# Four attention layers with 64-wide heads as one unrolled flow over eight batches

## The diff under test

Layers 4, 7, 9 and 10 get a function of their own, `flow`. It is unrolled over the eight batches, with no loop and no barrier inside. The projections of batch u+1 are cut into items of one PSUM bank (for queries and keys two blocks of 256 columns, for values one of 512) and put into two slots of each attention step of batch u; the output projection is cut into two items a batch, also in slots, and those of batches 4 to 6 wait until the steps of the last batch, which have no projections to carry. Items go round three PSUM banks; their copies are dealt out as two to ScalarE and one to VectorE. Scores have one set of banks, two, in place of two sets. The sums are no longer applied behind the product: VectorE multiplies the 128x1024 exponentials of a step by their reciprocals, in SBUF, ahead of the transposes. GpSimd's spreading and the two transposes a step go. The causal layer's mask is added over 384 columns a head in place of 512.

The diff, without declarations, the norm cut into pieces (`norm_piece`), and the copies of items:

```diff
+class Flow:
...
+    def __init__(self, L):
+        self.NSU = L.H // 2
+        self.GT = B * self.NSU
+        self.items = []
+        self.at = {}
+        self.prologue = 0
+        turn = 0
+        for u in range(-1, B):
+            prep = []
+            if u < 0:
+                prep += [("hT", 0, 0), ("hT", 1, 0)]
+            if u + 1 < B:
+                prep += [("q", u + 1, c) for c in range(0, L.nch, 2)]
+                prep += [("k", u + 1, c) for c in range(0, L.nch, 2)]
+                prep += [("v", u + 1, (t, c)) for t in range(2) for c in range(0, L.NV, BANK)]
+            if 0 <= u and u + 2 < B:
+                prep += [("hT", u + 2, 0)]
+            late = []
+            if 1 <= u <= B - 4:
+                late = [("o", u - 1, q) for q in range(2)]
+            if u == B - 1:
+                late = [("o", v, q) for v in range(B - 4, B - 1) for q in range(2)]
+            slots = 2 * self.NSU
+            placed = [(x * slots // len(prep), 0, n, it) for n, (x, it) in enumerate(zip(range(len(prep)), prep))]
+            if late:
+                first = 4
+                placed += [(first + x * (slots - first) // len(late), 1, n, it)
+                           for n, (x, it) in enumerate(zip(range(len(late)), late))]
+            if prep and prep[-1][0] == "hT":
+                placed[len(prep) - 1] = (slots - 1, 0, len(prep), prep[-1])
+            placed.sort(key=lambda e: e[0:3])
+            for slot, _, _, (kind, v, c) in placed:
+                engine = "v"
+                if kind != "o":
+                    engine = "aav"[turn % 3]
+                    turn += 1
+                where = -1 if u < 0 else u * slots + slot
+                self.at.setdefault(where, []).append(len(self.items))
+                self.items.append((kind, v, c, engine))
+        self.last = []
...
+    def slot(self, g, half):
+        return self.at.get(2 * g + half, []) if g < self.GT else []
...
+    def bank(self, n):
+        return (2, 3, 7)[n % 3]
...
+def flow(k, layer):
+    nc, L = k.nc, ATTN[layer]
...
+    QT = ring(0, 2, L.NC)
+    KT = ring(2 * L.NC * S, 2, L.NC)
+    V = [k.W[:, (4 + b) * L.NC * S:(5 + b) * L.NC * S].rearrange("p (t n) -> p t n", t=2) for b in range(2)]
+    OT = ring(6 * L.NC * S, 4, L.NC)
+    def columns(qt):
+        if masked:
+            return (0, 2 * P) if qt else (2 * P, 3 * P)
+        return qt * S, (qt + 1) * S
...
+    def norm_part(dve, u, i):
+        p = u // 2
+        if u % 2:
+            return
+        if i == 0 and p == NPAIR - 1:
+            dve.wait_ge(k.copied_v, F_.copied(F_.ends("o", 1), "v"))
+        if i == 5:
+            dve.wait_ge(k.prod_ready, F_.ends(("hT",), 2 * p + 1))
+            if L.res_h:
+                dve.wait_ge(k.res_ready, p * (L.out_bias + L.res_h) + 1)
+        norm_piece(k, dve, lambda t: k.X[:, (p + 1) % NPAIR, t, :], i, 9 * p, ROOT * p)
...
+    def tensor_item(pe, n):
+        kind, u, c, engine = F_.items[n]
+        out = k.ps[:, F_.bank(n), :]
+        a = u % 2
+        if n >= 3:
+            before = F_.items[n - 3][3]
+            pe.wait_ge(k.copied_v if before == "v" else k.copied_a, F_.copied(n - 2, before))
+        if kind == "hT":
+            if u >= 2:
...
+        elif kind == "q":
+            copies(pe, F_.ends(("hT",), u))
+            for x in range(2):
+                for m in range(KD):
+                    i = nc.tensor.matmul(out[:, x * S:(x + 1) * S], wq[:, m, (c + x) * P:(c + x + 1) * P],
...
+            t, c0 = c
+            for m in range(KD):
+                i = nc.tensor.matmul(out, kv_in[0:kr, m, a * S + t * P:a * S + (t + 1) * P], wv[:, m, c0:c0 + BANK],
+                                     start=m == 0, stop=m == KD - 1)
+        else:
+            pe.wait_ge(k.o_copied, (u + 1) * NSU)
+            for m in range(L.NC):
+                i = nc.tensor.matmul(out[:, 0:D], OT[u % 4][:, m, c * P:(c + 1) * P], wo[:, m, :],
+                                     start=m == 0, stop=m == L.NC - 1)
...
+        @block.gpsimd
+        def _(pool):
+            n = 0
+            for p in range(NPAIR):
+                x = k.X[:, p, :, :]
+                if p:
+                    pool.wait_ge(k.h_ready, TT * p)
+                if L.res_h:
+                    nc.gpsimd.tensor_tensor(x, x, k.h[:], ALU.add).then_inc(k.res_ready, 1)
+                    n += 1
+                if L.out_bias:
+                    if L.res_h:
+                        pool.wait_ge(k.res_ready, n)
+                    bo = k.w(layer, "bo", A).unsqueeze(1).to_broadcast([P, TT, D])
+                    nc.gpsimd.tensor_tensor(x, x, bo, ALU.add).then_inc(k.res_ready, 1)
...
+        @block.scalar
+        def _(act):
+            for n in F_.at[-1]:
+                scalar_item(act, n)
+            for g in range(GT + 1):
+                if g:
+                    act.wait_ge(k.pT_ready, 2 * g)
+                    nc.scalar.activation(k.PT[:, (g - 1) % 2, 1, 0:used], k.ps[:, 5, 0:used],
+                                         ACT.Copy).then_inc(k.pT_copied_a, 1)
+                if g < GT:
+                    for j in range(2):
+                        act.wait_ge(k.negmax_ready, 2 * g + j + 1)
+                        for qt in range(2):
+                            m = 2 * j + qt
+                            lo, hi = columns(qt)
+                            nc.scalar.activation(probs(g, j, qt), k.ps[:, j, lo:hi], ACT.Exp,
+                                                 bias=k.nm[:, g % 16, m:m + 1],
+                                                 accum_out=k.sums[:, g % 16, m:m + 1]).then_inc(k.probs_ready, 1)
+                for n in F_.slot(g, 0):
+                    scalar_item(act, n)
+                if g:
+                    u, i = divmod(g - 1, NSU)
+                    act.wait_ge(k.av_ready, g)
+                    nc.scalar.activation(OT[u % 4][:, i, :], k.ps[:, 6, 0:S], ACT.Copy).then_inc(k.o_copied, 1)
+                for n in F_.slot(g, 1):
+                    scalar_item(act, n)
+        @block.tensor
+        def _(pe):
+            for n in F_.at[-1]:
+                tensor_item(pe, n)
+            for g in range(GT + 1):
+                if g < GT:
+                    u, i = divmod(g, NSU)
+                    a = u % 2
+                    if i == 0:
+                        copies(pe, F_.ends("qk", u))
+                    if g:
+                        pe.wait_ge(k.probs_ready, 4 * g)
+                    if masked:
+                        for j in range(2):
+                            nc.tensor.matmul(k.ps[:, j, 0:used], k.identb[:], k.triangle[:],
+                                             start=True, stop=False, skip_group_check=True)
+                    for qt in (1, 0):
+                        lo, hi = columns(qt)
+                        for j in range(2):
+                            rows = slice(j * L.dh, (j + 1) * L.dh)
+                            m = nc.tensor.matmul(k.ps[:, j, lo:hi], QT[a][rows, i, qt * P:(qt + 1) * P],
+                                                 KT[a][rows, i, 0:hi - lo], start=not masked, stop=True,
+                                                 skip_group_check=masked)
+                            if qt == 0:
+                                m.then_inc(k.scores_ready, 1)
+                if g:
+                    s = g - 1
+                    u, i = divmod(s, NSU)
+                    pe.wait_ge(k.probs_scaled, s + 1)
+                    for j in range(2):
+                        if s:
+                            pe.wait_ge(k.pT_copied_a if j else k.pT_copied_v, s)
+                        for n, (kt, qt) in enumerate(tiles):
+                            m = nc.tensor.transpose(k.ps[:, 4 + j, n * P:(n + 1) * P],
+                                                    probs(s, j, qt)[:, kt * P:(kt + 1) * P], k.ident[:])
+                        m.then_inc(k.pT_ready, 1)
+                for n in F_.slot(g, 0):
+                    tensor_item(pe, n)
+                if g:
+                    if i == 0:
+                        copies(pe, F_.ends("v", u))
+                    if s:
+                        pe.wait_ge(k.o_copied, s)
+                    pe.wait_ge(k.pT_copied_v, s + 1)
+                    pe.wait_ge(k.pT_copied_a, s + 1)
+                    for kt in range(2):
+                        q0 = P * kt if masked else 0
+                        for j in range(2):
+                            m = nc.tensor.matmul(k.ps[j * L.dh:(j + 1) * L.dh, 6, q0:S],
+                                                 V[u % 2][:, kt, (2 * i + j) * L.dh:(2 * i + j + 1) * L.dh],
+                                                 k.PT[:, s % 2, j, kt * S:(kt + 1) * S - q0],
+                                                 start=kt == 0, stop=kt == 1, skip_group_check=True)
+                    m.then_inc(k.av_ready, 1)
+                for n in F_.slot(g, 1):
+                    tensor_item(pe, n)
+            for n in F_.last:
```

(236 more changed lines are left out.)

## The program it belongs to

```python
def _L1_xattn_ref(x, context, Wq, Wk, Wv, Wo, bo):          # layer 7 is the same
    HEADS, DIM_HEAD = 16, 64                                  # layer 10: 8 heads of 64
    q, k, v = split_heads(x @ Wq), split_heads(context @ Wk), split_heads(context @ Wv)
    sim = jnp.einsum('bhid,bhjd->bhij', q, k) * 64 ** (-0.5)
    out = jnp.einsum('bhij,bhjd->bhid', jax.nn.softmax(sim, axis=-1), v)
    return merge_heads(out) @ Wo + bo

def _L3_attn_ref(x, Wq, Wk, Wv, Wo):                        # layer 9, 16 heads of 64
    scores = einsum('bqhd,bkhd->bhqk', q / 8, k) + causal_mask
    return x + einsum('bhqk,bkhd->bqhd', softmax(scores), v) @ Wo

x = x + _L1_xattn_ref(_layernorm(x), ctx_768, ...)          # layer 4
x = x + _L2_xattn_ref(_layernorm(x), ctx_768, ...)          # layer 7
x = x + _L3_attn_ref(_layernorm(x), ...)                    # layer 9
x = x + _L3_xattn_ref(_layernorm(x), ctx_768, ...)          # layer 10
```

## Baseline

| | before |
|---|---|
| time, median of 3 | 3870.96 us (3868.8 to 3872.2) |
| the profiled execution: its own time, its span | 3869.87 us, 3868.1 us |
| TensorE matmul busy | 3321.1 us, 86% |
| VectorE busy | 1724.6 us, 45% |
| ScalarE busy | 1382.7 us, 36% |
| GpSimd busy | 333.3 us, 9% |
| exponential, 128x256, mean of one | 473 ns |
| maxima of one score bank, mean of one | 684 ns |
| granted TensorE clock, mean | 0.901 |

### One profiled run, no edit

How to read it: one execution, slowest core, us unless ns; L and a number is a source line. 1 busy time by engine, 2 the same in 40 slices (tenths; PEclk the granted TensorE clock), 3 DMA queues, 4 the chain that set the end, 5 groups by cost and what they waited for, 6 DMA issues and landing times. The chain is left out here.

```text
span 3868.1 us, 49901 instructions
## 1 busy us (share of the span) xinstructions
PE 3321.1 (86%) x16800; PEld 1979.3 (51%) x16860; DVE 1724.6 (45%) x4389; ACT 1382.7 (36%) x4676; POOL 333.3 (9%) x728
## 2 busy tenths in 40 slices
PE   7998868878999988789999999899999999972994
PEld 4555544444555555455555555564555555541663
DVE  5665573354433454446545433336433444442002
ACT  4554422223433443246544433300333443420110
POOL 1000001010000000000001000000000110113003
PEclk9999985688999996579999999999999999985997
DMA  1000000000000000010000000210000000022112
GB/s 47 0 0 17 8 21 40 0 0 16 1 4 4 4 14 1 0 45 0 0 26 5 0 4 4 116 80 3 21 0 0 0 6 5 4 107 116 55 55 76
DMA packets 18571, 87.50 MB, mean 23 GB/s; under 512 B 2286, under 2 KB 10701, under 8 KB 15040
## 3 DMA queue, kind: packets, MB, share of 16 engines
q1 hardware_dynamic: 15424, 79.03, 5.4%
q0 software_dynamic: 3072, 7.50, 0.7%
HBM read 72.74 MB, written 14.68 MB: 23 GB/s over the span
## 5 line engine op out<-in xcount | busy, mean ns | idle before, releaser
L743 ACT ACTIVATE Pb<-ps,nm 128x256 f32<-128x256 f32 (+1 forms) x1664 | 724.7, 448 | 765.2 <-DVE nm L1016 665.5
L1016 DVE TENSOR_REDUCE nm<-ps 128x2 f32<-128x512 f32 (+1 forms) x896 | 523.0, 627 | 143.5 <-PE ps L832 140.4
L849 PE MATMUL ps<-ident,Pb 128*128 128x128 f32 x2944 | 475.2, 290 | 110.9 <-ACT PT L752 52.2
L849 PEld LDWEIGHTS ps<-ident,Pb 128*128 128x128 f32 x2944 | 318.8, 144 | 296.4 <-ACT Pb L743 168.6
L832 PE MATMUL ps<-work 64*128 64x256 f32 (+3 forms) x3328 | 447.5, 390 | 0.0
L889 PE MATMUL ps<-PT,work 128*64 128x256 f32 (+3 forms) x3328 | 427.3, 377 | 2.0
L795 PE MATMUL ps<-hT,arena 128*128 128x512 f32 (+1 forms) x576 | 289.4, 664 | 69.8 <-PEq L207 67.6
L832 PEld LDWEIGHTS ps<-work 64*128 64x128 f32 (+1 forms) x3328 | 271.6, 193 | 147.1 <-issue 87.3
L685 POOL COPY rexp<-rs 128x128 f32<-128x128 f32 x560 | 150.5, 297 | 2276.9 <-DVE rs L1029 2276.9
L743 ACT ACTIVATION_READ_ACCUMULATOR Pb<-ps,nm 128x1 f32 x1664 | 338.9, 204 | 0.0
L1053 DVE TENSOR_TENSOR work<-ob,ps 128x256 f32<-128x256 f32 (+1 forms) x288 | 119.1, 414 | 399.7 <-ACT ob L760 379.8
(11 more groups left out here) (245 smaller groups left out, 3467.4 us busy)
## 6 DMA issues: line engine op xcount, KB each, us to landing
work<-moe SPq DMA_DIRECT2D x10, 2048.0 KB, 27.3
arena<-moe SPq DMA_DIRECT2D x6, 2048.0 KB, 13.7
arena<-w SPq DMA_DIRECT2D x2, 4224.0 KB, 13.2
cT<-ctxT SPq DMA_DIRECT2D x16, 384.0 KB, 3.4
arena<-w SPq DMA_DIRECT2D x1, 4096.0 KB, 13.6
xb<-work SPq DMA_DIRECT2D x2, 2048.0 KB, 9.1
Pb<-xb SPq DMA_DIRECT2D x8, 512.0 KB, 4.8
arena<-w SPq DMA_DIRECT2D x2, 1282.0 KB, 5.7
```

Of the source, the lines that this page charges most:

```text
L743: nc.scalar.activation(k.Pb[:, s % 2, m, 0:keys], k.ps[:, 2 * (s % 2) + j, q * S:q * S + keys], ACT.Exp, bias=k.nm[:, s, m:m + 1], accum_o ...
L849: i = nc.tensor.transpose(k.ps[:, 4 + j, o:o + P], k.Pb[:, u % 2, 2 * j + qt, kt * P:(kt + 1) * P], k.ident[:])
L1016: nc.vector.tensor_reduce(k.nm[:, s, 2 * j:2 * j + L.nt], src, AX.X, ALU.max, negate=True).then_inc(k.negmax_ready, 1)
```

## On the chip

New time over old: 0.958, so faster.

The changed kernel takes 3709.09 us (3701.95 to 3712.42, four runs) against 3871.17 us of the kernel before; the ratio is 0.958, with a 95% interval of 0.956 to 0.960. The profiled execution took 3712.42 us, its span is 3710.4 us.

What follows compares the result with a forecast made beforehand. The prediction took TensorE to bound the four layers. About 245 us saved in their batches, less 90 us given back at the layers' ends, led to 3712 us, 8 times in 10 between 3665 and 3775.

Steps and rivals of the forecast that it cites:

- TensorE bounds these layers: Layers 4, 7, 9 and 10: TensorE limits the time, being busy 94 to 95% in layer 4 at a clock near 1.00.
- A batch needs 53.2 us: Middle batch of layers 4 and 7: TensorE's work with its transposed input takes 53.2 us, 8.5 less than before.
- The sum by layers: Four layers: 68 us saved in each of 4 and 7, 65 causal, 45 with 8 heads; 90 given back.
- prologue, drain and first steps: Ends of each of the four layers: nothing stands between their parts, giving back 20 to 25 us each, 90 us.
- The reciprocals' transposes: Each attention step on TensorE: removing the transposed reciprocals saves 0.37 us a step, 3.0 us a batch.
- The cycle through one set of score banks: Attention step: transposes, copy, exponentials, reciprocal and scaling, handovers take 5.4 us, hidden under 6.6 us except with few items.
- The way to end slower: VectorE and ScalarE queues: cycle and items add up, 8.1 us a step, 3960 us in all; chance of slower 0.05.

## Afterwards

### Why the prediction was right, and which term was mis-sized

The prediction was 3712 us with a range of 3665 to 3775; 3709.09 us was measured. Its sum for the four layers was 155 us less, and 159.3 us were measured. That the two agree to 4 us is in part luck: terms that were too high in the gain of a batch and too high in what the ends of a layer cost cancel. An item below is a part of a projection that fills one PSUM bank; two of them stand in most attention steps of the new kernel. Point by point:

- **"TensorE bounds these layers" held.** With two unused transposes of the identity added to every step of the changed kernel the four layers took 39.4 us more behind the product and 41.5 us more ahead of it. At the net pitch of those transposes, mostly 0.19 us a step behind the product and 0.23 ahead of it, 224 steps are 43 and 50 us, so most of it showed. With the scaling left out they took only 14.2 us less.
- **A batch needs 53.2 us, all of it TensorE's work: low by 2.4.** A middle batch with 16 heads takes 55.58 us. Its items were taken at the pitch of long rows of projections, 1.74 us; between the parts of a step they take 1.82 to 1.91 us, with 12 items some 1.6 us. Another 1.2 us are two waits around the step that has no item between transposes and product. Against this the transposes of a step take 0.93 us and not 1.02, some 0.6 us. So the gain on a middle batch is 6.1 us and not 8.5. Of the 8.5 the prediction gave 3.0 to the reciprocals' transposes and 5.5 to waits; with two transposes a step put back behind the product the batch took 56.99 us, so 1.4 are the transposes and 4.7 the rest, and the lower clock at a pair's start, which the prediction did not name, is in these 4.7.
- **The sum by layers: errors of opposite sign.** 68 us less 22.5 for prologue, drain and first steps made 45.5 us for each of layers 4 and 7; measured 42.4 and 38.5. Eight batches at 6.1 us are 49 us, so in layer 4 the ends of the layer gave back 6 to 7 us and not 22.5, and that made up for most of what the batches lacked. The same way it had 42.5 us for the causal layer and 22.5 us for the one with 8 heads; measured 47.5 and 30.9. The edges themselves were small: 25.0 us from layer 4's start to its first scores, of which 21 are projections that have to be made anyway, and 8.5 us of output items after its last product. The last batch's steps, which have no projections, are filled by the output items kept for them (six steps of 6.4 to 6.6 us), and two go at 5.1 us.
- **The reciprocals' transposes, 0.37 us a step and 3.0 us a batch (83 us in all): the mis-sized term.** Put back into the changed kernel behind the product they cost 39.4 us, not 83. In the trace of before 0.37 us is right as a distance of starts. But between product and item the pair has 0.28 us, and the item behind it is 0.09 us shorter: 0.19 us net. A part of the rest falls into waits. So about 40 of the 159 us come from the work taken off TensorE, and about 120 from everything else: the order of the work, the missing loop, and the clock.
- **The cycle through one set of score banks, 5.4 us, hidden under 6.6 us of a step: held.** It is 5.07 us in the steps without items, and steps with two items take 6.75 us. Steps with one item, which by TensorE's pitches hold 4.84 us of work, also take 5.07 us; there are such steps in the sixth and seventh batch.
- **The way to end slower** (items and cycle adding up in the in-order queues of VectorE and ScalarE) did not occur: steps with two items go at TensorE's pace. With the projections in one piece they do add to the cycle, but on TensorE, behind the last step of a batch.

The main cause of the measured outcome is the placement of the projections between the parts of the attention steps, which keeps TensorE supplied. With the projections of a batch moved behind its last step, and all else as in the changed kernel, the four layers took 1848.0 us, 264.2 us more, and 105.0 us more than before the change; TensorE's work in a middle batch was the same (54.2 and 54.3 us busy, 63.77 and 55.58 us long, both at a granted clock of 1.00). So the missing loop, the missing barriers and the lighter TensorE load are no gain without the placement. They are a part of the gain with it: of the about 120 us, 28 are waits for TensorE's sequencer at the ends of loop iterations (42.7 us before, 14.7 after), and up to 22 are the lower clock (the time lost to it in the four layers is 33 us before, 11 after). No run has the old step order unrolled, so how the remaining some 70 us divide between the slots and other differences stays open. The causal layer's smaller mask is no part of it worth naming: mask and scores there take 1.3 us less. The parts do not add, and the two columns of this table differ in loop, barriers and score banks as well as in placement:

| four layers, us | projections ahead of all steps, loop over pairs | between the steps, unrolled |
|---|---|---|
| old division | 1743.0 | 1616.0 (modelled: two transposes a step, no division) |
| scaling on VectorE, no transposes | 1867.5 | 1583.8 |

In the loop the scaling costs 124 us, of which up to 49 may be a lower granted clock in that run; in the flow the same exchange gains 32 us. In the loop the maxima of a step come behind the scaling of the one before it in VectorE's queue, and first maximum, exponentials, reciprocal and scaling make 4.10 us a step where TensorE has 3.1 us of work. In the flow TensorE has 6.75 us of work in a step with two items, and 5.07 us of chain fit under it. The chain, by the timeline of the last steps without items in layer 4 after:

```profile
1340.68 1.09 PE L1406 MATMUL ps<-ident,Pb 128*128 128x128 f32 x8 [0.34 <-DVE Pb L1469]
1341.74 0.68 DVE L1453 COPY PT<-ps 128x512 f32<-128x512 f32 x1
1341.81 0.60 ACT L1353 ACTIVATE PT<-ps 128x512 f32<-128x512 f32 x1 [2.38 <-PE ps L1406]
1342.30 0.47 ACT L1361 ACTIVATE Pb<-ps,nm 128x256 f32<-128x256 f32 x1
...
1344.26 0.18 DVE L1459 RECIPROCAL rs<-sums 128x4 f32<-128x4 f32 x1 [1.84 <-ACT Pb L1361]
...
1344.47 1.23 DVE L1469 TENSOR_TENSOR Pb<-Pb,rs 128x1024 f32<-128x1024 f32 x1
...
1345.75 1.09 PE L1406 MATMUL ps<-ident,Pb 128*128 128x128 f32 x8 [0.34 <-DVE Pb L1469]
```

Transposes at 1340.68, ScalarE's copy of the transposed half at 1341.81, exponentials from 1342.30, reciprocal at 1344.26, scaling at 1344.47, the next transposes at 1345.75: 5.07 us, and TensorE waits in it.

Where the 42.4 us of layer 4 went: the start-to-start distances of TensorE's matmuls, summed by kind, with the waits taken out and shown by themselves (only those inside the layer).

| TensorE in layer 4, us | before | after |
|---|---|---|
| waits | 28.1 | 18.0 |
| transposed reciprocals | 24.3 | 0 |
| transposes of the exponentials | 74.7 | 61.3 |
| queries | 61.7 | 59.8 |
| keys and values | 110.2 | 118.0 |
| scores, products, output projection, transposed input | 198.3 | 197.8 |
| sum | 497.3 | 454.9 |

The queries of before hold 6.3 us of lower clock (the last section), those of after 0.6; the new items cost 4 us more for the queries and 8 us more for keys and values. The transposes of the exponentials, 64 groups of eight, are 13 us cheaper: 0.93 us a group with an item behind it, where most groups before took 1.19 to 1.33 us and the shortest 1.02.

Put back behind the product, the two transposes a step have 19.7 us in this layer; 3.7 us of waits and 3.7 us of their neighbours' time go for it, so that the layer is 12.3 us longer. The old division had a multiplication on VectorE and a copy on GpSimd besides; the run that stands for it in the table has neither, so 1616.0 is taken as a lower bound for a flow with the old division, which no run measured.

### What to carry to other kernels

Work moved from the bounding engine to one in the dependent chain pays only where the chain has room: the same exchange cost 75 to 124 us in the old order, by how much of it the clock is given, and gained some 32 us in the new. Get the room first, by putting independent matmuls between the parts of a step, and check it with one number, the chain's length against TensorE's work a step. Don't price a short instruction of a busy TensorE by the distance of starts in the old order alone; part of it may come back in its neighbour or fall into a wait, and putting it back tells.

### What the runs showed of the hardware

Most pairs of the old kernel began at a lower clock. At the end of an iteration TensorE has nothing but the barrier and the next one's start. Timeline of TensorE before, around one such edge and at the starts of the third and fourth pair:

```profile
1064.22 7.07 PE L858 MATMUL ps<-arena,work 128*128 128x256 f32 x32
1073.40 15.70 PE L795 MATMUL ps<-hT,arena 128*128 128x512 f32 x32 [2.11 <-PEq L207]
...
1196.82 15.70 PE L795 MATMUL ps<-hT,arena 128*128 128x512 f32 x32 [2.10 <-PEq L207]
...
1320.23 14.00 PE L795 MATMUL ps<-hT,arena 128*128 128x512 f32 x32 [2.10 <-PEq L207]
```

and windows behind the starts of the second and fourth pair (granted clock is the third number from the end):

```profile
1074.00:1078.00 4.00, 4.00 (x7) 1.67 (x6) 0.75 (x1) 0.00 (x0) 1.82 (x1) 0.57 0.31 98
1078.00:1082.00 4.00, 4.00 (x10) 1.71 (x9) 0.75 (x1) 0.69 (x1) 0.00 (x0) 1.00 0.00 0
1321.00:1325.00 4.00, 4.00 (x10) 1.71 (x9) 0.75 (x1) 0.69 (x1) 1.62 (x1) 1.00 0.30 98
```

At the second pair the granted clock was 0.57 over four microseconds and then 1.00; TensorE had been busy at a granted clock of 1.00 before the gap of 2.1 us. The 32 matmuls took 15.70 us, 1.70 more than the same 32 at the fourth pair, where the clock stayed at 1.00 behind a gap of the same length. The third pair was as the second, and the layer's first 32 took 16.92 us. So such an edge doesn't always lower the clock, and the traces don't show what decides it; with the scaling alone added to the old kernel only the first of layer 4's four pairs began at the lower clock. Layer 4 of before lost 6.3 us in this way; in the flow there is one start, with 7.73 us for a batch's queries where 7.17 us were measured at full clock in the run with projections in one piece, 0.6 us. The 0.57 is a mean of the two levels, 1.2 and 2.4 GHz, over the four microseconds. The Trainium skill, TensorE: Matmul & The Clock Gate, section "What's actually happening", has these two levels only; the trace agrees so far as a mean can. The barrier and the loop's start cost these layers 2.1 us of waiting a pair, and 1.7 us or more of slow matmuls at three of the four pairs of layer 4.

The pitch of a group of eight matmuls depended on its neighbours. An item took 1.91 us directly behind the product with the values, 1.82 us with two transposes between, and 1.73 us where two transposes in place of the product came behind it. The transposes of the exponentials took 1.02 us ahead of the product and 0.93 us ahead of an item. Why was not tried.
